# Decoder layer: inverse softmax sums applied in the output stage, and eight of 13 key tiles turned by DMA

### What does this kernel compute?

```python
q = _rmsnorm(q, q_norm_w)              # 32 heads of 128, 1024 queries in all
k = _rmsnorm(jnp.repeat(k, 4, axis=1), k_norm_w)   # 8 key heads, 1601 keys of each sequence
scores = jnp.einsum('bhqd,bhkd->bhqk', q, k) * scale + attention_mask
probs = jax.nn.softmax(scores, axis=-1)
out = jnp.einsum('bhqk,bhkd->bhqd', probs, v)
return out.transpose(0, 2, 1, 3).reshape(bsz, q_len, H * HD) @ Wo.T
```

### What does the change do?

The load of the broadcast inverse sums leaves the attention stage, and VectorE takes the output out of its bank with the scale alone. In the output stage each of the 64 loads of attended values is followed by a broadcast load of its inverse sums, and GpSimd multiplies the two before ScalarE and VectorE split the result. DMA turns eight key tiles (ND = 8) and TensorE five; position 11 becomes one of the DMA-turned tiles, and the banks of the turning are counted within a unit.

```diff
-    ND = 7
+    ND = 8
     NP = NT - ND
     DW = ND * P
-    P_AT = (0, 1, 2, 5, 8, 11)
-    P_TILES = (7, 8, 9, 12, 10, 11)
+    P_AT = (0, 1, 2, 5, 8)
+    P_TILES = (8, 9, 10, 12, 11)
...
-    TURN_AT = {2: 3, 5: 4, 8: 5, 10: 0, 11: 1, 12: 2}
+    TURN_AT = {2: 3, 5: 4, 10: 0, 11: 1, 12: 2}
+    EXP_AT = {2: 1, 5: 2, 8: 3}
+    FREES_BANK = (NP - TB, NP - TB, NP, TB, TB)
...
-    def t_bank(m):
-        return psum[:, SB + m % TB, :]
+    def t_bank(n):
+        return psum[:, SB + n % TB, :]
...
-        def load_inverse(i, u):
-            wait_apart(sp, inv_out, inv_landed(4 * unit(i, u) + 3), sp_passed)
-            wait_apart(sp, o_done, done(unit(i, u) - 1), sp_passed)
-            sp.dma_start(inv_b[:], iS[unit(i, u)].rearrange("j q -> (j q)").partition_broadcast(P)).then_inc(inv_in, 16)
...
-            if pos == 6:
-                load_inverse(i, u)
...
         def take_o(i, u):
-            dve.wait_ge(inv_in, inv_landed(unit(i, u)))
             dve.wait_ge(o_out[u % 2], landed(BODY * i + u // 2 * 2 - 1))
             wait_apart(dve, pv_done, done(pv_step(i, u, NT - 1)), dve_passed)
-            dve.scalar_tensor_tensor(o_sb[:, u % 2], o_bank(i, u), guards.v_up, inv_b[:], ALU.mult, ALU.mult
-                                     ).then_inc(o_done, 1)
+            dve.tensor_scalar(o_sb[:, u % 2], o_bank(i, u), guards.v_up, None, ALU.mult).then_inc(o_done, 1)
...
-            pe.wait_ge(pT_lo_done, done(step - TB))
+            pe.wait_ge(pT_lo_done, done(step - FREES_BANK[n]))
...
     def load_o(sp, n):
         t, c = tile(n)
         sp.dma_start(o_raw[:, n % OR], oS[t // 2 * QUADS + c, t % 2]).then_inc(o_in[n % OR], 16)
+        if n >= IR:
+            sp.wait_ge(o_scaled, SCALED_BEFORE + n - IR + 1)
+        item = t // 2 * QUADS + c
+        sp.dma_start(inv_b[:, n % IR].rearrange("p (u h q) -> p u h q", u=2, h=2),
+                     iS[2 * item:2 * item + 2].rearrange("u (h t) q -> t u h q", t=2)[t % 2].partition_broadcast(P)
+                     ).then_inc(inv_in[n % IR], 16)
...
+    def scale_o(pool, n):
+        pool.wait_ge(o_in[n % OR], 16 * (n // OR + 1))
+        pool.wait_ge(inv_in[n % IR], 16 * (n // IR + 2))
+        pool.tensor_tensor(o_raw[:, n % OR], o_raw[:, n % OR], inv_b[:, n % IR], ALU.mult).then_inc(o_scaled, 1)
...
-        act.wait_ge(o_in[n % OR], 16 * (n // OR + 1))
+        act.wait_ge(o_scaled, SCALED_BEFORE + n + 1)
```

More of the change, by code:

```diff
@@ L1973, in attention @@
     AT = {0: 1, 3: 2, 6: 3, 9: 0}
-    TURN_AT = {2: 3, 5: 4, 8: 5, 10: 0, 11: 1, 12: 2}
-    assert NP * BODY % RING == 0 and NP * BODY % TB == 0 and KP == NT * P and len(P_AT) == NP
+    TURN_AT = {2: 3, 5: 4, 10: 0, 11: 1, 12: 2}
+    EXP_AT = {2: 1, 5: 2, 8: 3}
+    FREES_BANK = (NP - TB, NP - TB, NP, TB, TB)
+    assert NP * BODY % RING == 0 and NP == 5 and TB == 3 and KP == NT * P and len(P_AT) == NP
     ends = [0, KP, KP + NT * HD, KP + NT * HD + 2 * QW]
@@ L1997, in attention @@
     pT_dma = [chip.at(f"pT_dma{s}", [P, 2 * ND, QW], place, F16) for s, place in enumerate((46976, 16768))]
-    o_sb = chip.at("o_sb", [P, 2, QW], 51456)
-    inv_b = chip.at("inv_b", [P, QW], 50560)
+    o_sb = chip.at("o_sb", [P, 2, QW], 20864)
     t_min = chip.small("t_min", [P, 2 * QT])
@@ L2019, in attention @@
     turned = [sem(f"pd_in{s}") for s in range(2)]
-    inv_out, inv_in = sem("x_in0"), sem("x_in1")
+    inv_out = sem("x_in0")
     pT_done, pT_lo_done = sem("pT_done"), sem("pT_lo_done")
@@ L2442, in split_p @@
             act.wait_ge(pv_done, done(pv_before(i, u, n)))
-            act.copy(pT_hi[:, m % RING], t_bank(m)).then_inc(pT_hi_act, 1)
+            act.copy(pT_hi[:, m % RING], t_bank(n)).then_inc(pT_hi_act, 1)
             if n == TAIL_AT:
@@ L2452, in position @@
                 split_p(i, *turn(u, pos))
-            if pos in (2, 5, 8) and after:
-                exp(act, i, u + 1, TURN_AT[pos] - 2)
+            if pos in EXP_AT and after:
+                exp(act, i, u + 1, EXP_AT[pos])
             if pos == NT - 1 and exists(i, u + 2):
@@ L2457, in position @@
             if pos in (2, 8) and after:
-                halves_hi_act(act, i, u + 1, TURN_AT[pos] - 2)
+                halves_hi_act(act, i, u + 1, EXP_AT[pos])
             if pos == 0 and splits_kq(i, u):
@@ L2520, in split_p @@
             r = slice(0, 96 if n == TAIL_AT else P)
-            dve.tensor_tensor(pT_lo[r, m % RING], t_bank(m)[r], pT_hi[r, m % RING], ALU.subtract).then_inc(pT_lo_done, 1)
+            dve.tensor_tensor(pT_lo[r, m % RING], t_bank(n)[r], pT_hi[r, m % RING], ALU.subtract).then_inc(pT_lo_done, 1)
         def invert(i, u):
@@ L2578, in transpose_p @@
         def transpose_p(i, u, n):
-            m, step, kt = NP * u + n, turn_step(i, u, n), P_TILES[n]
+            step, kt = turn_step(i, u, n), P_TILES[n]
             if n == 0:
@@ L2583, in transpose_p @@
                 pe.wait_ge(tail_done, done(tile(i, u, QT - 1)))
-            pe.wait_ge(pT_lo_done, done(step - TB))
+            pe.wait_ge(pT_lo_done, done(step - FREES_BANK[n]))
             for j in range(QT):
-                last = pe.transpose(t_bank(m)[:, P * j:P * (j + 1)], p_sb[u % 2][:, j, P * kt:P * (kt + 1)], ident)
+                last = pe.transpose(t_bank(n)[:, P * j:P * (j + 1)], p_sb[u % 2][:, j, P * kt:P * (kt + 1)], ident)
             last.then_inc(pT_done, 1)
@@ L2650, in wait_attention_stored, with wait_inverses_stored, output_and_experts @@
         eng.wait_ge(chip.sem(f"o_out{s}"), landed(B * H // 2 - 1))
-def output_and_experts(chip, oS, x1S, WoT, AT, routeT, BwT, out):
+def wait_inverses_stored(eng, chip, units):
+    eng.wait_ge(chip.sem("x_in0"), landed(TT + 4 * units - 1))
+def output_and_experts(chip, oS, iS, x1S, WoT, AT, routeT, BwT, out):
     sem, psum, ident, raw = chip.sem, chip.psum, chip.ident, chip.raw
@@ L2666, in output_and_experts @@
     EARLY_LOADS = (2, 6, 10)
+    EARLY_SCALED = {(-2, 4): 0, (-2, 8): 1, (-1, 1): 2}
+    AHEAD_O = LEAD + 1
+    IR = 2
     w_raw = raw[:, 0:WR * 2 * D].rearrange("p (r h n) -> p r h n", r=WR, h=2)
+    inv_b = chip.at("inv_b", [P, IR, W], 51072)
     o_raw = raw[:, WR * 2 * D:WR * 2 * D + OR * W].rearrange("p (r n) -> p r n", r=OR)
@@ L2697, in output_and_experts @@
     o_in = [sem(f"o_in{s}") for s in range(OR)]
+    inv_in, o_scaled = [sem(f"kvw_in{6 + s}") for s in range(IR)], sem("kvw_hi_done")
+    SCALED_BEFORE = 8 + 2 * PRODUCTS + 2
     x1_in, expert_loaded, consts = [sem(f"x1_in{s}") for s in range(2)], sem("consts_in"), sem("ident_done")
@@ L2748, in first_loads @@
             load_o(sp, FIRST_AT[u, pos])
-        if (u, pos) == (3, 0):
+        if (u, pos) == (3, 1):
             load_o(sp, WR)
@@ L2758, in load_ahead @@
                 wait_attention_stored(sp, chip)
+                wait_inverses_stored(sp, chip, 2 * B * G)
             sp.wait_ge(o_lo_done, n + 1)
@@ L2795, in gpsimd @@
         for n in SLOTS:
+            if len(EARLY) <= n + AHEAD_O < STEPS:
+                scale_o(pool, n + AHEAD_O)
             for t in range(TT):
@@ L2840, in early_gpsimd @@
     def early_gpsimd(pool, u, kt):
+        if (u, kt) in EARLY_SCALED:
+            scale_o(pool, EARLY_SCALED[u, kt])
         if (u, kt) in EARLY:
@@ L2881, in vector @@
         dve.wait_ge(o_lo_done, len(EARLY))
+        wait_attention_stored(dve, chip)
         for n in SLOTS:
@@ L2990, in decoder_layer @@
         x1T_lo = chip.at("x1T_lo", [P, CT, T], AT_R1 + CT * T, F32R)
-        output = output_and_experts(chip, oS, x1S, WoT, AT, routeT, BwT, out)
+        output = output_and_experts(chip, oS, iS, x1S, WoT, AT, routeT, BwT, out)
         attend = attention(chip, mask, qS.rearrange("b g d h q -> (b g) d (h q)"), kS, vS, rS, iS, oS, output)
```

### Where does the old version spend its time?

One profiled execution on the slowest core, in us unless ns is written; L12 is line 12 of the kernel. 1 busy time (PEld: TensorE's weight loads), 2 busy tenths in 40 slices (PEclk: granted clock), 3 DMA queues, 4 the chain that ended last, 5 costly groups with the idle time before them and its releaser, 6 DMA issues.

```text
span 2430.4 us, 45071 instructions
## 1 busy us (share of the span) xinstructions
PE 2383.0 (98%) x12414; PEld 1650.8 (68%) x12414; DVE 1829.1 (75%) x2707; ACT 1593.3 (66%) x3248; POOL 1463.5 (60%) x1365
## 2 busy tenths in 40 slices
PE   9999999999999999999999999999999999999998
PEld 8878888888888886555555555555555555556887
DVE  5899999996865446777777777777777777776544
ACT  3187787787552556677777777777777777776321
POOL 0077877787640236787777777777777777763000
PEclk9999999999999999999999999999999999999999
DMA  6334433443364446888888888888888888879432
GB/s 232 119 101 120 130 106 110 130 112 112 120 211 135 150 133 199 196 177 194 186 197 182 196 183 202 193 184 197 185 198 183 198 183 200 193 145 244 149 109 65
DMA packets 749053, 398.43 MB, mean 164 GB/s; under 512 B 493265, under 2 KB 696145, under 8 KB 748977
## 3 DMA queue, kind: packets, MB, share of 16 engines
q1 hardware_dynamic: 748976, 397.52, 64.6%
HBM read 183.85 MB, written 96.11 MB: 115 GB/s over the span
## 4 chain that ended last, share of the span: by engine, by line
PE 45%; SPq 33%; issue 10%; DMA 8%; DVE 1%; POOL 1%; ACT 1%; POOLq 0%; ACTq 0%; DVEq 0%
SPq L2192 20%; PE banks L206 12%; PE banks L208 11%; PE banks L207 11%; PE banks L1137 8%; DMA inverse_sums<-p_invT 6%; SPq L2199 3%; SPq L2163 2%; SPq L2210 2%; PE banks L436 2%; SPq L2204 1%; SPq L103 1%; SPq L2140 1%; SPq L2157 1%; SPq L104 1%
## 5 line engine op out<-in xcount | busy, mean ns | idle before, releaser
L1058 DVE TENSOR_SCALAR_CACHE_REDUCE flags<-abs_s,thr 128x1376 bf16<-128x1376 f32 x256 | 403.7, 1643 | 1.1
L2521 DVE TENSOR_TENSOR pT_lo<-banks,pT_hi 128x512 f16<-128x512 f32 (+1 forms) x384 | 257.5, 684 | 157.2 <-ACT pT_hi L2443 157.2
L206 PE MATMUL banks<-k_hi,q_hi 128*128 128x416 f16 (+1 forms) x1024 | 342.9, 335 | 8.9 <-DVE t_min L2482 4.5
L207 PE MATMUL banks<-k_lo,q_hi 128*128 128x416 f16 (+1 forms) x1024 | 341.3, 333 | 0.0
L208 PE MATMUL banks<-k_hi,q_lo 128*128 128x416 f16 (+1 forms) x1024 | 341.1, 333 | 0.0
L2443 ACT CAST pT_hi<-banks 128x512 f16<-128x512 f32 x384 | 215.4, 585 | 161.9 <-PE banks L2586 160.9
L2482 DVE CUSTOM_DVE_ANT_0 p_even<-banks,minus_mask,guard_scalars 128x1664 f32<-128x1664 f32 x128 | 249.2, 1947 | 33.3 <-PE banks L208 33.2
L2482 DVE CUSTOM_DVE_ANT_0 p_odd<-banks,minus_mask,guard_scalars 128x1664 f32<-128x1664 f32 x128 | 249.4, 1948 | 30.3 <-PE banks L208 29.4
L2414 ACT ACTIVATE p_even<-p_even,t_min 128x1601 f32<-128x1601 f32 x128 | 209.3, 1635 | 3.0 <-DVE t_min L2486 2.2
L2414 ACT ACTIVATE p_odd<-p_odd,t_min 128x1601 f32<-128x1601 f32 x128 | 209.2, 1634 | 1.0 <-DVE t_min L2486 0.2
L914 ACT ACTIVATE k_sb<-banks,rstd 128x128 f32<-128x128 f32 x392 | 106.8, 384 | 114.6 <-POOL rstd L810 114.6
(11 more groups left out here) (286 smaller groups left out, 6512.3 us busy)
## 6 DMA issues: line engine op xcount, KB each, us to landing
raw<-keys SPq DMA_DIRECT2D x32, 800.5 KB, 4.5
keys<-kT_sb SPq DMA_DIRECT2D x50, 512.0 KB, 5.0
values<-v_sb SPq DMA_DIRECT2D x50, 512.0 KB, 3.6
raw<-values SPq DMA_DIRECT2D x32, 768.0 KB
queries<-qT_sb SPq DMA_DIRECT2D x64, 256.0 KB, 2.7
raw<-queries SPq DMA_DIRECT2D x32, 512.0 KB, 5.3
r_sb<-query_roots SPq DMA_DIRECT2D x32, 512.0 KB, 6.5
inv_b<-inverse_sums SPq DMA_DIRECT2D x64, 256.0 KB, 3.5
```

The costliest lines, as they stand in the source:

```text
L206: pe.matmul(out, a_hi, b_hi, start=start, stop=False)
L207: pe.matmul(out, a_hi, b_lo, start=False, stop=False)
L1058: bits.done(dve.tensor_scalar(flags[:, tt % 2], abs_s[:, tt], thr[:, tt:tt + 1].bitcast(F32), 0.0, ALU.is_lt, ALU.add, accum_out=out[:, tt ...
L2521: dve.tensor_tensor(pT_lo[r, m % RING], t_bank(m)[r], pT_hi[r, m % RING], ALU.subtract).then_inc(pT_lo_done, 1)
```

### How long did it take before?

| | before |
|---|---|
| time, median of three runs | 2434.52 us |
| span of the profiled execution | 2430.4 us |
| PE busy | 2383.0 us (98%) |
| DVE busy | 1829.1 us (75%) |
| ACT busy | 1593.3 us (66%) |
| POOL busy | 1463.5 us (60%) |
| DMA queue q1, share of 16 engines | 64.6% |

### What happened to the run time?

New time over old: 1.0136, so slower.

The changed kernel takes 2467.12 us (median of four runs, 2464.4 to 2467.49) against 2433.82 us before: a ratio of 1.0136, with a 95% interval of 1.012 to 1.0152. It is slower by 33 us, where 17 us less were forecast, and the time lies above the stated range of 2394 to 2442 us.

A forecast was written before the change was run, and what follows sets the result against it. TensorE was taken to pace attention, the sync engine's queue hardly slower. TensorE alone would give about 33 us (2402 us); with the queue just keeping up, about half arrives, 17 us: 2417 us, range 2394 to 2442 us.

The forecast's parts named there:

- nothing on the path: Output stage: 64 added broadcasts and multiplications on an idle engine, DMA at a third of its time, would cost no time.
- TensorE's saved transposes give about 28 us: Attention stage: one group of four transposes less per unit, 0.44 us each, over 64 units gives about 28 us.
- the sync engine's issue grows with the tiles: Attention queue: eight tiles per transposing DMA for seven add up to 1.5 us a unit; two thirds of that was taken.
- the moved broadcast frees the attention stage: Attention: the queue loses some 1.3 us a unit; TensorE's 0.57 us eviction wait, in some units, shrinks, a few us more.
- The way to the other side that was named: Attention: issue grows in full, transposes land late for each unit's first turned tile, unit grows 0.2 us, 2447 us; slower: 0.20.

### Why was the prediction wrong?

**The main cause is in the output stage, which the forecast held to be free.** It said that the 64 broadcasts and multiplications go to an idle engine with DMA at a third of its time, "nothing on the path". From the last eviction of attention to the end the time rose from 204.2 to 238.8 us, 34.6 us, which is the whole loss. The cause is the full multiplication on GpSimd behind the full broadcast, in series between each load and the cast and split that need it. With GpSimd multiplying one column in place of 512, and all loads and waits kept, the 63 distances between the stage's steps took 192.9 us, against 221.7 us after and 187.7 us before, so 29 of the 34 us went with the multiplication. With the multiplication kept and the broadcast sent to one partition in place of 128 they took 201.7 us, so 20 of the 34 us went with the load. The two overlap: it takes both. ScalarE's casts, which waited for TensorE alone before, waited 37.5 us for GpSimd after, and 9.3 and 17.1 us in these two kernels.

GpSimd is idle there, but two things made its place in the chain count. First, once in eight steps the sync engine waits for a finished tile before it issues the next loads. Before the change there was enough slack behind that wait: ScalarE's cast still waited for TensorE. After it the plain load takes 4.4 us to land (2.8 us before) and the broadcast behind it 4.2 us, with DMA busy 0.53 of the time in place of 0.34 (in the steps from the 17th on); the multiplication adds 1.3 us, and in the tile's end that was looked at the cast waits 5.46 us for GpSimd. So "DMA at a third of its time" did not make the loads free either. Second, VectorE is slowed beside GpSimd's multiplication: its split of the values takes 1.00 us in the mean in place of 0.69, the last norm 1.03 in place of 0.54, and that norm is what the waiting sync engine needs.

Taking away other links of this chain gave part of the time each: the broadcast to one partition 19 us, the tile's wait two steps later 7 us, and a third buffer 4 us, which is within the spread of the runs. How the 29 us divide between the multiplication's own length and VectorE's slowing was not tried. With the broadcast to one partition VectorE was as slow (1.05 us for a split), and the 47 step distances from the 17th step on took 152.7 us against 144.0 us before: behind a short load the two together cost 9 us there, where 24 us were lost.

Two smaller terms stand beside it, and the forecast had neither. TensorE's granted clock, 1.00 through this stage before, fell to 0.50 (1.2 in place of 2.4 GHz) in such waits and stayed low behind them, for example from 2372.8 to 2379.4 us around the end of a wait of 3.59 us; from the steps that it lengthened this is some 4 to 5 us of the 34, an estimate, and a consequence of the waits. And the change makes VectorE wait for the last stored values of attention at the start of the stage, since the buffer of these values now lies where the stage writes: the distance from the third step to the fourth is 8.8 us in place of 2.7. With that wait later the first 16 steps gained 3 us.

The lengths of the slowed instructions fit an exclusive lock between VectorE and GpSimd. One split of VectorE began 0.31 us after a pair of GpSimd's multiplications and ended 0.6 us after the first of them would have, 1.53 us in all for work of 0.69 us, and the pair took 2.99 us in place of the 2.5 us that it takes where VectorE leaves it alone. The Trainium skill, page "SBUF — State Buffer", section "Who interferes with whom", says that a VectorE instruction with two inputs in SBUF contends with a GpSimd instruction that reads SBUF, and that the port pair they share is an exclusive lock. The trace agrees as far as these lengths go. The norm, with one input from SBUF and two scalars, was slowed too, from 0.54 us alone to 1.52 us at most.

**That TensorE's saved transposes give about 28 us: the mechanism failed.** The 0.44 us a unit were there, but the group stood between the scores at positions 6 and 9, whose distance was 4.58 us before for 4.42 us of TensorE's work. It was set by ScalarE's cast of the halves, its cast of new queries, the cast of the turned tile, VectorE's split, and the mask pass that frees the score banks. Taking TensorE's work down to 3.98 us gained nothing, and the distance rose to 4.68 us, as the eighth tile lengthens the cast in that chain from 0.94 to 1.04 us (the sizes agree; the cast's length alone was not tried). With ScalarE's cast of queries and values put two positions later the distance fell to 4.42 us and attention became 10.6 us shorter. The only stretch where TensorE alone sets the time, from the score at 9 to the one at 0 (5.94 us), lost no work.

**That the sync engine's issue grows with the tiles: wrong.** It is 1233 ns per transposing DMA with seven tiles and 1243 ns with eight, under 0.1 us a unit where the forecast took 1.0. The forecast weighed the queue against TensorE as if one of the two paced the stage, and missed ScalarE and VectorE between two scores. The eighth tile nevertheless costs: 14.8 us with the broadcast moved, 20.7 us with it in place. Of the 14.8 us some 6 lie in the stretch from the score at 6 to that at 9 (4.58 to 4.68 us, 64 units), and some 6 in the stretch from 0 to 3 (4.41 to 4.50 us), whose cause stays open.

**That the moved broadcast frees the attention stage: right, and larger than the "few us" given to TensorE's wait for the eviction.** With the broadcast moved and seven tiles as before, attention ended 14.2 us earlier, and the distance of the scores at 0 and 3 fell from 4.67 to the 4.41 us of the loop. This gain and the loss by the eighth tile cancel: 14.2 against 14.8 us.

**The way to the other side that was named** (the issue grows in full and a unit by 0.2 us, 2447 us) is not what happened: the issue did not grow, and a unit took 19.60 us before and 19.53 us after. Its size is near the eighth tile's cost taken alone (0.19 us a unit with the broadcast moved, 0.26 us with it in place), by another way, and the gain from the broadcast hid it.

### What carries over to other kernels?

Price a saving in the stretch between the two waits where it falls, and not by the stage's mean: list the distances between the events that repeat (here the four scores), subtract the engine's own work, and only a stretch without rest can gain. An idle engine is not a free place for work that stands in series with a load: count the latency that it adds behind the longest hold of the queue, the latency that its extra transfers add to the loads beside it (2.8 to 4.4 us here), and the work of the other engine that it slows (VectorE here). Look for the loop's minimum (4.41 us between two scores here) before changing its contents.

### What did the runs show of the hardware that was not expected?

Issuing a transposing DMA takes the same time for seven tiles (1233 ns) as for eight (1243 ns); the landing goes from 3.0 to 3.2 us. GpSimd's 128x512 float32 multiplication takes 1.27 us where VectorE leaves it alone, and beside it VectorE's 128x512 subtraction takes up to 1.78 us in place of 0.69 us, and a norm of one input from SBUF up to 1.52 us in place of 0.54 us. A second load beside each load of 128x512 float32 values takes the landing of the first from 2.8 to 4.4 us, with DMA busy 0.53 of the time in place of 0.34; with the broadcast to one partition it is 2.9 us.
